# Queries stored by feature instead of by tile, and the output steps of attention moved to earlier chunks

### What does this kernel compute?

```python
for l in range(L):                                     # 2 layers
    q = ((x @ Wq[l].T + bq[l]) * scaling).reshape(n, H, DH)
    k = (x @ Wk[l].T).reshape(n, H, DH)
    v = (x @ Wv[l].T).reshape(n, H, DH)
    scores = jnp.einsum('ehd,ehd->eh', q[tgt], k[srcidx])
    m = jax.ops.segment_max(scores, tgt, num_segments=n)
    p = jnp.exp(scores - m[tgt])
    s = jax.ops.segment_sum(p, tgt, num_segments=n)
    w = p / (s[tgt] + 1e-16)
    agg = jax.ops.segment_sum(w[:, :, None] * v[srcidx], tgt, num_segments=n)
    attn = agg.reshape(n, D) @ Wo[l].T + bo[l]
    x = _batchnorm(x + attn, g1[l], beta1[l])
    ff = jax.nn.relu(x @ W1[l].T + b1[l]) @ W2[l].T + b2[l]
    x = _batchnorm(x + ff, g2[l], beta2[l])
```

### What was edited?

The queries are kept by feature (`q_feat`, rows are head and dimension, first the high halves and then the low ones) instead of by tile. The store of a chunk is two transfers of 128 partitions instead of four of 64; the load of a tile is four transfers, each of 64 rows by 8 heads by 125 nodes of float16, instead of two of 64 rows by 2,000 values. In the loop, the two loads of the high halves go out at the tile's first head and those of the low halves at the second. The six output steps go to earlier chunks, each picked up in the chunk after it, and the statistics of a pair of tiles are taken one unit earlier.

```diff
-HEAD0 = 6
+HEAD0 = 5
-EXTRA = {(1, 4): ("T", 0), (2, 2): ("T", 1), (3, 2): ("O", 0), (3, 4): ("O", 1), (4, 2): ("O", 2), (4, 4): ("O", 3)}
+EXTRA = {(1, 2): ("T", 0), (2, 0): ("T", 1), (2, 2): ("O", 0), (3, 0): ("O", 1), (3, 2): ("O", 2), (4, 0): ("O", 3)}
...
-    q_tiles = dram("q_tiles", [NT * DH, H * 2 * P], F16)
+    q_feat = dram("q_feat", [2 * D, N], F16)
...
-        q_both = [sb(ctx, f"q_both{b}", [128, FC * 2, 2, P], F16) for b in range(2)]
+        q_hi = [sb(ctx, f"q_hi{b}", [128, FC, CH], F16) for b in range(2)]
+        q_lo = [sb(ctx, f"q_lo{b}", [128, FC, CH], F16) for b in range(2)]
...
-        STORED = 8 * 16
+        STORED = 6 * 16
...
-                        for t in range(2):
-                            rows_of = q_tiles[bass.ds((2 * c + t) * DH, DH), :].rearrange("d (c o x) -> d o c x", o=2, c=FC)
-                            for odd in range(2):
-                                sp.dma_start(rows_of[:, odd, :, :], q_both[b][64 * odd:64 * odd + 64, t::2, :, :].rearrange(
-                                    "p c s n -> p c (s n)")).then_inc(staged[b], 16)
+                        for part, tile in ((0, q_hi[b]), (1, q_lo[b])):
+                            sp.dma_start(q_feat[part * D:(part + 1) * D, nodes].rearrange("(c p) n -> p c n", p=128),
+                                         tile[:, :, :]).then_inc(staged[b], 16)
...
-                        act.copy(q_both[b][:, :, 0, :], by_tile(qf)).then_inc(halves, 1)
+                        act.copy(q_hi[b][:, :, :], qf[:, :, :]).then_inc(halves, 1)
...
-                        dve.tensor_tensor(q_both[b][:, :, 1, :], by_tile(qf), q_both[b][:, :, 0, :], ALU.subtract).then_inc(splits, 1)
+                        dve.tensor_tensor(q_lo[b][:, :, :], qf[:, :, :], q_hi[b][:, :, :], ALU.subtract).then_inc(splits, 1)
...
-        def extra_before(u, k):
-
-            return EXTRA.get(divmod((u % H) * NKC + k - 1, NKC))
...
-                def load_queries(t):
+                def load_queries(t, part):
+                    b = t % 2
                     for half in range(2):
-                        sp.dma_start(queries[t % 2][64 * half:64 * half + 64, :, :, :].rearrange("d h s n -> d (h s n)"),
-                                     q_tiles[t * DH:(t + 1) * DH, :]).then_inc(q_loaded[t % 2], 16)
+                        sp.dma_start(queries[b][64 * half:64 * half + 64, :, part, :],
+                                     q_feat[part * D:(part + 1) * D, t * P:(t + 1) * P].rearrange("(h d) n -> d h n", h=H)
+                                     ).then_inc(q_loaded[b], 16)
...
                 for t in range(2):
-                    load_queries(t)
+                    for part in range(2):
+                        load_queries(t, part)
...
                         if h == 0:
                             sp.wait_ge(maxed, U0 + H * (t - 1))
-                            load_queries(t)
+                        if h < 2:
+                            load_queries(t, h)
...
-                        pe.wait_ge(q_loaded[b], 32 * ((T0 + u // H) // 2 + 1))
+                        pe.wait_ge(q_loaded[b], 64 * ((T0 + u // H) // 2 + 1))
...
-                        step = extra_before(u, k)
+                        step = EXTRA.get((u % H, k - 1))
```

More of the change, by code:

```diff
@@ L713, in projections @@
 def projections(nc, sem, psum, sb, g, layer):
-    xt, keys, values, vec, q_tiles = g["xt"], g["keys"], g["values"], g["vec"], g["q_tiles"]
+    xt, keys, values, vec, q_feat = g["xt"], g["keys"], g["values"], g["vec"], g["q_feat"]
     VB = 2
@@ L740, in projections @@
         staged = [sem("qk_stored0"), sem("qk_stored1")]
-        STORED = 8 * 16
+        STORED = 6 * 16
         def bank_view(ps):
             return ps[:, :, 0:2 * CH]
-        def by_tile(tile):
-            return tile[:, :, :].rearrange("p c (t n) -> p (c t) n", t=2)
         def pairs(tile):
```

### What does the profiler show before the change?

How to read it: one execution, slowest core, us unless ns; L and a number is a source line. 1 busy time by engine, 2 the same in 40 slices (tenths; PEclk the granted TensorE clock), 3 DMA queues, 4 the chain that set the end, 5 groups by cost and what they waited for, 6 DMA issues and landing times. The chain is left out here.

```text
span 3668.6 us, 71642 instructions
## 1 busy us (share of the span) xinstructions
PE 3052.5 (83%) x24162; PEld 2379.0 (65%) x24162; DVE 2390.8 (65%) x6716; ACT 1893.5 (52%) x3792; POOL 2259.5 (62%) x1979
## 2 busy tenths in 40 slices
PE   1460996555699899999999987998999999999982
PEld 1220443232476688888888877776888888888871
DVE  6898552232111788888888875115888888888858
ACT  0120342222122677777778860225777777777812
POOL 2888888888100677777777750004777777777703
PEclk9995998777799999999999998999999999999995
DMA  9444553433322989989999960227899999999804
GB/s 367 60 83 91 137 119 58 92 67 56 98 50 55 174 161 163 165 161 168 166 169 171 168 128 32 48 56 140 167 170 169 166 164 167 169 167 164 150 18 117
DMA packets 1255274, 476.46 MB, mean 130 GB/s; under 512 B 1203974, under 2 KB 1229599, under 8 KB 1246118
## 3 DMA queue, kind: packets, MB, share of 16 engines
q1 hardware_dynamic: 1114032, 440.24, 61.0%
q0 software_dynamic: 133120, 0.80, 3.6%
q10 hardware_dynamic: 7788, 31.21, 2.5%
HBM read 138.70 MB, written 70.75 MB: 57 GB/s over the span
## 5 line engine op out<-in xcount | busy, mean ns | idle before, releaser
L1179 DVE CUSTOM_DVE_ANT_0 prob<-s_ps,mask 125x500 f32<-125x500 f32 x1600 | 1057.1, 673 | 273.4 <-PE s_ps L1026 209.6
L961 POOL TENSOR_TENSOR staged<-prob,staged 125x500 f16<-125x500 f32 x960 | 1067.6, 1119 | 147.6 <-ACT staged L955 89.2
L1116 ACT ACTIVATE prob<-prob,neg_max 125x1000 f32<-125x1000 f32 (+1 forms) x960 | 954.5, 994 | 129.5 <-DVE scrap L1185 128.3
L1026 PE MATMUL s_ps<-keys,queries 128*125 128x500 f16 x3200 | 945.6, 378 | 30.1 <-DMA queries<-q_tiles 16.1
L372 POOL DMA_INDIRECT counts<-count,cell x320 | 755.2, 2360 | 166.6 <-issue 95.1
L1057 PEld LDWEIGHTS o_ps<-values,across 125*125 125x125 f16 x7680 | 590.9, 138 | 197.7 <-issue 41.1
L1057 PE MATMUL o_ps<-values,across 125*125 125x128 f16 x7680 | 606.2, 222 | 35.6 <-DMA across<-staged 34.8
L955 POOL CAST staged<-prob 125x500 f16<-125x500 f32 x640 | 386.9, 604 | 383.2 <-ACT prob L1116 233.3
L1192 DVE TENSOR_TENSOR p_lo<-t_ps,p_hi 125x500 f16<-125x500 f32 x640 | 431.6, 674 | 88.6 <-ACT p_hi L1126 87.9
L1037 PE MATMUL t_ps<-identity,prob 125*125 125x125 f32 x2560 | 412.3, 283 | 6.5 <-ACT agg L1136 6.5
L1126 ACT CAST p_hi<-t_ps 125x500 f16<-125x500 f32 x640 | 361.9, 565 | 91.3 <-PE t_ps L1037 91.1
(11 more groups left out here) (139 smaller groups left out, 3721.5 us busy)
## 6 DMA issues: line engine op xcount, KB each, us to landing
mask<-bias_rows SPq DMA_DIRECT2D x200, 218.8 KB
counts<-xt ACTq DMA_DIRECT2D x8, 3054.0 KB, 38.1
parts<-counts SPq DMA_DIRECT2D x20, 1093.8 KB
bias_rows<-edge_bias SPq DMA_DIRECT2D x20, 1093.8 KB
queries<-q_tiles SPq DMA_DIRECT2D x80, 250.0 KB, 4.2
pair_row<-pair_flat SPq DMA_DIRECT2D x40, 437.5 KB
across<-staged SPq DMA_TRANSPOSE x960, 3.2
q_tiles<-q_both SPq DMA_DIRECT2D x80, 125.0 KB
```

The costliest lines, as they stand in the source:

```text
L961: engine.tensor_tensor(here[0:P, BPC:2 * BPC, 0:P], prob[u % PROBS][:, k * KC:(k + 1) * KC].rearrange("p (s c) -> p s c", s=BPC), here[0:P ...
L1026: mm = pe.matmul(s_ps[n % SB][:, 0:KC], lhsT=queries[b][:, h, part, :], rhs=keys[:, h, c * KC:(c + 1) * KC], start=(part == 0), stop=(part ...
L1116: act.activation(here, here, ACT.Exp, bias=neg_max[u % 4][:, :], accum_out=sums[u // H % 2][:, u % H, piece:piece + 1]).then_inc(exped, 1)
L1179: dve.tensor_tensor_reduce(out=prob[u % PROBS][:, at], in0=s_ps[n % SB][:, 0:KC], in1=bias[b][:, at], scale=1.0, scalar=MASKED, op0=ALU.ad ...
```

### What were the times without the change?

| | |
|---|---|
| median of 3 runs | 3678.05 us (3670.43 to 3688.54) |
| profiled execution | 3670.43 us, span 3668.6 us |
| TensorE matmul busy | 3052.5 us (83%) |
| VectorE busy | 2390.8 us (65%) |
| GpSimd busy | 2259.5 us (62%) |
| ScalarE busy | 1893.5 us (52%) |
| packets of the SP and ACT queues (q1) | 1,114,032, 440.24 MB, 61.0% of 16 engines |
| attention, first layer | about 1189 to 2160 us of the span |

### Faster or slower?

Change in run time: +1.4%.

The changed kernel took 3726.06 us (median of 4 runs, 3720.33 to 3743.36) against 3674.71 us for the kernel before in the same comparison: ratio 1.0145, 95% interval 1.0106 to 1.0183, so slower by 1.4%. The profiled execution's span grew from 3668.6 to 3729.7 us; waits are read from such single executions, which lie up to 11 us from the median of their kernel. Microseconds that are worked out from a ratio are that uncertain.

What follows compares the result with a forecast made beforehand. Attention was taken as bound by TensorE and almost as much by the SP queue's DMA. The sum was 3678 + 40 (loop loads) + 4 (layer starts) = 3722 us, output steps plus or minus 5, within 3678 to 3795 us.

Steps and rivals of the forecast that it cites:

- the short runs of the query load: Attention's query load in 2,048 runs of 250 bytes delays transposes: 40 us in the loop, 4 us at layer starts.
- 1.1 us for each load: New TensorE wait in attention for each of the loop's 36 query loads, 40 us in all.
- The two bursts: Tile's query load ahead of transposes in successive units, adding 1.4 to 2.2 us against 2.6 us idle DMA a tile.
- its rival: Attention: idle DMA swallows packets, spread load disturbs less, earlier output steps free VectorE; about 3665 us, faster given 0.06.
- The start of a layer: First scores, already waiting 16.1 us for queries, wait 2 us more at each layer's start: 4 us.
- the term for the output steps: Attention's output steps move two to four chunks earlier; waits for turned sums 4.6 us in 800: plus or minus 5 us.
- The simpler copies in the projections: ScalarE's and VectorE's simpler copies bring nothing, since projections are TensorE-bound.

### Why was the prediction right in the sum and wrong in its parts?

The prediction was 3722 us, within 3678 to 3795; measured were 3726 us. That the sum came out is luck: it gave 44 us to the short runs of the query load, which cost about 21 us, nothing to the number of transfers, which cost about 20 us, and nothing to the output steps beyond plus or minus 5 us, which cost about 25 us.

**The load of the queries as a whole came out near its forecast: 44 us forecast for the loop and the starts, 1.03% or 38 us measured** with the new layout alone (3709.01 us, interval 0.73% to 1.32%; 30 us by the medians). The reasoning was that transposes on the same, nearly full DMA queue come later, and that TensorE, which uses a turned chunk three chunks on, waits for them. TensorE's waits for turned chunks went from 34.8 to 54.8 us with the layout alone, and the time of a tile in the loop from 49.0 to 49.9 us. The queries themselves are not awaited in the loop: a tile's load goes out while the tile before it is worked on, some six units ahead of its first score, and TensorE waits for queries only twice, at the starts of the layers. What comes late is what stands behind the load.

**The cause of those 38 us was only half what the prediction said.** It priced packets alone, at 1.1 us for each load; the short runs by themselves cost 0.6 us (21 us over 36 loads). With 2,000-byte runs in the new four transfers over two heads the kernel already took 0.55% longer, 20 us; cutting the same transfers into 250-byte runs brought it to 1.13%, 21 us more. The first half goes with the number of transfers. Two transfers over two heads cost nothing (3673.47 us, ratio 0.9983), four at the old place 0.31%, four over two heads 0.55%. In the traces the SP queue issues a query transfer in 0.6 to 0.8 us, a transpose in about 1.3 us and a mask piece in 1.0 us. In the unit that holds most of a load it was issuing for 5.6 us before and 5.8 us with two transfers over two heads, but for 6.3 us or more in every kernel with four (7.3 us with four short ones in one burst), where a unit takes 6.1 us. With four long transfers it issues 0.8 to 0.9 us more in a tile and the tile takes 0.5 to 0.6 us longer; with four short ones over two heads 1.2 us more, and 0.9 to 1.0 us. Issue time as the mechanism fits these rows, but is argued from them and not shown by a run of its own; doubling the transfers also doubled the long runs from 128 to 256 a tile, a part that no run separated. At the price seen for 1,792 more packets a tile, 21 us, 128 more come to an estimated 1.5 us, if it scales.

**The two bursts were counted in the forecast as an aggravation, and in its rival as a relief; with short runs they are a relief.** With all 2,048 short runs of a tile in one burst the kernel took 3755.58 us, 2.3% more than before. For the turned chunks of a tile's first unit TensorE then waited 2.0 us on average, against 0.3 us both before and with the short runs over two heads, where the chunks of the second unit are awaited for 0.9 us instead (0.3 us before). With long runs no difference between one burst and two is shown. The lengths of the runs are worth 2.0% in one burst and 0.6% in two.

**The start of a layer was about right.** Forecast were 4 us for both layers; TensorE's wait for the first queries grew from 16.1 to 19.5 us.

**The step that failed is the term for the output steps: plus or minus 5 us were given, and they cost 0.69%, 25 us.** The new chunks alone took 3700.12 us (interval of the ratio 1.0040 to 1.0097; 21 us by the medians). It also took the steps to move two to four chunks, but the first and third products by Wo move five. The prediction looked at the wrong row. It read how long a transpose of a chunk had waited for a PSUM bank that ScalarE had to copy (4.6 us in 800), not how far the product by Wo stands behind the turned sums that it needs. Before, the second turn of the sums stood at unit 2 chunk 2 and the first product at unit 3 chunk 2, five chunks later; after, they stand at unit 2 chunks 0 and 2, two chunks apart. ScalarE copies the sums in between, in its own order. One such place in the kernel after, ScalarE:

```profile
1630.21 0.61 ACT L946 CAST staged<-prob 125x500 f16<-125x500 f32 x1 [3.30 <-issue]
1630.72 1.12 ACT L1111 ACTIVATE prob<-prob,neg_max 125x1000 f32<-125x1000 f32 x1
1631.76 0.19 ACT L1111 ACTIVATION_READ_ACCUMULATOR prob<-prob,neg_max 125x1 f32 x1
1631.85 0.55 ACT L1121 CAST p_hi<-t_ps 125x500 f16<-125x500 f32 x1
1632.30 0.37 ACT L1131 COPY agg<-t_ps 128x250 f32<-128x250 f32 x1
```

and TensorE in the same microseconds (the scores and the products of the high and low halves between them left out):

```profile
1628.31 0.38 PE L1063 MATMUL t_ps<-identity,agg 125*128 125x125 f32 x2
1628.53 0.60 PE L1032 MATMUL t_ps<-identity,prob 125*125 125x125 f32 x4
...
1630.28 0.63 PE L1052 MATMUL o_ps<-values,across 125*125 125x128 f16 x8
1632.81 1.13 PE L1074 MATMUL t_ps<-agg,wo_sb 128*128 128x125 f32 x8 [1.90 <-ACT agg L1131]
```

TensorE has turned the sums by 1628.7 us. ScalarE copies them at 1632.30, behind a staging cast, for which it had stood idle 3.30 us, an exponential of 1.12 us and another cast. The product by Wo is next in TensorE's order, and it idles 1.90 us. What ScalarE had waited for is again the DMA queue: in the program the cast waits for the transpose that empties its staging buffer, and that transpose, issued at 1625.33, landed at 1630.12, 0.09 us before the cast began. In the kernel after, all 166 such casts that ScalarE stood idle for by over 0.3 us began about 0.09 us after that landing, and 26 of the 29 waits of the product by Wo had one just ahead of ScalarE's copy (36 of 38 with the new steps alone). Five chunks of distance had hidden this; two do not. In the kernel after the product by Wo waited so 29 times, 28.7 us in all; with the new steps alone 38 times, 26.3 us. With the first product one chunk later that wait was 3.1 us, and the kernel took 3687.61 us instead of 3700.12. That shows the distance as a cause and, by the point values, as the larger part of this loss; the intervals of the two ratios just overlap. The other part, 0.29% (0.06% to 0.52%), isn't settled: the waits for turned chunks were 53.8 us there against 34.8 us before, though the load of the queries was untouched, and other waits had shrunk by about half as much. Why earlier steps make turned chunks late stays open.

So the main cause of the 51 us is twofold. The load of the queries, in four transfers of short runs on the queue that also feeds TensorE its transposes, is worth 1.03%, about half of it the short runs and about half the additional transfers. The output steps are worth 0.69%, the larger part, by the point values, because the first product by Wo now stands two chunks behind the turned sums that it needs. The simpler copies in the projections changed nothing that shows: short runs loaded from rows stored and copied as before took 1.13%, no less than the new layout alone; and from 980 to 1190 us of either span TensorE is busy 206.0 us before and 206.5 us after.

The two parts measured one at a time, 38 and 25 us, add up to more than the whole by the ratios, 1.73% against 1.45%, a difference inside the intervals; by the medians they are 30 and 21 us and add up to the 51 us of the whole. Either way the forecast of 44 us came near the whole by pricing the short runs at twice what they cost and two other costs at nothing.

The Trainium skill's page "DMA: Bandwidth & Descriptors" says in its section "Specifications" that transfers need 512 bytes or more for the line rate. Run lengths of 250 against 2,000 bytes agree with its direction here, 3.9 against 2.9 us to landing for the same bytes; no run here shows where the threshold lies.

### What carries over to other kernels?

On a queue that also carries transfers which a busy engine awaits, count a load by its transfers, by its runs and by what stands behind it, and add up the issue time of each stretch against the stretch's length; the mean occupancy hides both. In this kernel short runs were better spread, and transfers not multiplied: two long transfers spread over two heads were free, four were not. When a step on TensorE moves, count the chunks between it and the step that feeds it through another engine, and read in that engine's timeline what it does first and what that waits for; a short wait in the trace of the old order says nothing of the new distance.

### What did the runs show of the hardware?

- The price of small packets depended on how they arrive: 1,792 more packets a tile cost 0.6 us a tile in two bursts (21 us over 36 loads in the loop) and 2.0 us in one (1.97%, 72 us over 36), with the same bytes in as many transfers.
- The number of transfers had a price even though none of them moved more bytes: 0.6 to 0.8 us of issue time each on the SP queue, and 20 us for 80 more transfers over two heads (which also had twice the runs, 256 a tile).
- The DMA engines' mean share (97% before, 95% after in the same 200 us) did not rise when 77,440 packets were added; the stages simply took longer. A share near its ceiling doesn't tell how much a kernel loses to it.
- A late transpose reached TensorE through ScalarE: in the kernel after, ScalarE stood idle by over 0.3 us before 166 of its 320 staging casts, and each of these began about 0.09 us after the landing of the transpose that empties its buffer.
- The granted clock was lower where TensorE waited more: in the two attention stretches it was at its lower level (1.2 GHz) for 31.1 us before and for 55.4 us after, with 62.8 and 108.9 us of idle time.
